# Layer normalisation by TensorE and VectorE without GpSimd, and another order of ScalarE's tasks in the scan

## What was changed

In normalise, a matrix `centrer` = identity - averager is made once; TensorE's matmul with it leaves the centred values in PSUM. ScalarE squares from there, and VectorE multiplies the PSUM values by the gain and the reciprocal root in one operation and adds the offset in another. GpSimd has no part. The leads of the stages change, and the zeros at the edges of the scratch tensor are stored after the loads. In the scan ScalarE's list of tasks has `front` (the decays) last.

```diff
-        xc = sb("xc_ln", [C, RING, SL])
-        pm = [... psum_tensor(f"pm{i}", [P, SL], F32)) for i in range(NM)]
+        px = [... psum_tensor(f"px{i}", [P, SL], F32)) for i in range(NX)]   # NX = 4, as NM was
...
 @block.sync
+                sp.dma_start(one[:, :], d["ident"][0:C, 0:C]).then_inc(ln_const, 16)
...
+                over_slices(sp, (0, load))
                 sp.wait_ge(ln_set, 1)
                 sp.dma_start(xn[:, :, 0:HALO] ..., zero[:, :, :]).then_inc(halo, 16)
                 sp.dma_start(xn[:, :, HALO + L:] ..., zero[:, :, :]).then_inc(halo, 16)
-                over_slices(sp, (0, load))
...
 @block.vector
+                nc.vector.tensor_tensor(centrer[:, :], one[:, :], averager[:, :], ALU.subtract).then_inc(centrer_made, 1)
...
-                def centre(b, s):
-                    dve.wait_ge(mean_ready, NS * b + s + 1)
-                    dve.wait_ge(added, NS * b + s + 1)
-                    after(dve, scaled, NS * b + s - RING + 1)
-                    nc.vector.tensor_tensor(xc[:, r, :], x1[:, r, :], pm[s % NM][0:C, :], ALU.subtract).then_inc(centred, 1)
-                def gain(b, s):
-                    nc.vector.tensor_scalar(xo[:, r, :], xs[:, r, :], lng[:, 0:1], lng[:, 1:2], ALU.mult, ALU.add).then_inc(affine, 1)
-                over_slices(dve, (4, add), (3, centre), (0, gain))
+                def scale(b, s):
+                    dve.wait_ge(rs_ready, NS * b + s + 1)
+                    after(dve, affine, NS * b + s - RING + 1)
+                    nc.vector.scalar_tensor_tensor(xs[:, r, :], px[s % NX][0:C, :], lng[:, 0:1], rs[:, r, :],
+                                                   ALU.mult, ALU.mult).then_inc(scaled, 1)
+                def shift(b, s):
+                    nc.vector.tensor_scalar(xo[:, r, :], xs[:, r, :], lng[:, 1:2], None, ALU.add).then_inc(affine, 1)
+                over_slices(dve, (5, add), (1, scale), (0, shift))
 @block.tensor
-                    after(pe, centred, NS * b + s - NM + 1)
-                    nc.tensor.matmul(pm[s % NM][0:C, :], averager[:, :], x1[:, s % RING, :], start=True, stop=True).then_inc(mean_ready, 1)
+                    after(pe, scaled, NS * b + s - NX + 1)
+                    nc.tensor.matmul(px[s % NX][0:C, :], centrer[:, :], x1[:, s % RING, :], start=True, stop=True).then_inc(centred, 1)
...
-                over_slices(pe, (2, mean), (0, variance))
+                over_slices(pe, (3, centre), (1, variance))
 @block.scalar
-                    nc.scalar.activation(sq[:, s % RING, :], xc[:, s % RING, :], ACT.Square).then_inc(squared, 1)
+                    nc.scalar.activation(sq[:, s % RING, :], px[s % NX][0:C, :], ACT.Square).then_inc(squared, 1)
...
-                over_slices(act, (4, square), (3, invert), (0, store))
+                over_slices(act, (4, square), (2, invert), (0, store))
-            @block.gpsimd
-                    nc.gpsimd.tensor_tensor(xs[:, r, :], xc[:, r, :], rs[:, r, :], ALU.mult).then_inc(scaled, 1)
-                over_slices(pool, (0, scale))
...
 # in scan
-                run(act, ("back", back), ("front", front), ("prep", prep), ("conv", conv))
+                run(act, ("back", back), ("prep", prep), ("conv", conv), ("front", front))
```

More of the change, by code:

```diff
@@ L520, in normalise @@
     RING = 8
-    NM = 4
+    NX = 4
     with ExitStack() as ctx:
@@ L529, in normalise @@
         averager = sb("averager", [C, C])
+        one = sb("one", [C, C])
+        centrer = sb("centrer", [C, C])
         lng = sb("lng", [C, 2])
@@ L541, in normalise @@
         xo = sb("xo", [C, RING, SL])
-        pm = [ctx.enter_context(nc.psum_tensor(f"pm{i}", [P, SL], F32)) for i in range(NM)]
-        pv = [ctx.enter_context(nc.psum_tensor(f"pv{i}", [P, SL], F32)) for i in range(NM)]
+        px = [ctx.enter_context(nc.psum_tensor(f"px{i}", [P, SL], F32)) for i in range(NX)]
+        pv = [ctx.enter_context(nc.psum_tensor(f"pv{i}", [P, SL], F32)) for i in range(NX)]
         ln_const = sem("ln_const")
         ln_set = sem("ln_set")
+        centrer_made = sem("centrer_made")
         loaded = [sem(f"ln_loaded{i}") for i in range(RING)]
@@ L549, in normalise @@
         added = sem("added")
-        mean_ready = sem("mean_ready")
         centred = sem("centred")
@@ L563, in _ @@
                 sp.dma_start(averager[:, :], d["averager"]).then_inc(ln_const, 16)
+                sp.dma_start(one[:, :], d["ident"][0:C, 0:C]).then_inc(ln_const, 16)
                 sp.dma_start(lng[:, 0:1], d["ln_g"].unsqueeze(1)).then_inc(ln_const, 16)
                 sp.dma_start(lng[:, 1:2], d["ln_b"].unsqueeze(1)).then_inc(ln_const, 16)
-                sp.wait_ge(ln_set, 1)
-                sp.dma_start(xn[:, :, 0:HALO].rearrange("b c t -> c b t"), zero[:, :, :]).then_inc(halo, 16)
-                sp.dma_start(xn[:, :, HALO + L:].rearrange("b c t -> c b t"), zero[:, :, :]).then_inc(halo, 16)
                 def load(b, s):
@@ L577, in _ @@
                 over_slices(sp, (0, load))
+                sp.wait_ge(ln_set, 1)
+                sp.dma_start(xn[:, :, 0:HALO].rearrange("b c t -> c b t"), zero[:, :, :]).then_inc(halo, 16)
+                sp.dma_start(xn[:, :, HALO + L:].rearrange("b c t -> c b t"), zero[:, :, :]).then_inc(halo, 16)
                 sp.wait_ge(halo, 32)
@@ L585, in _ @@
                 nc.vector.memset(zero[:, :, :], 0.0).then_inc(ln_set, 1)
-                dve.wait_ge(ln_const, 48)
+                dve.wait_ge(ln_const, 64)
+                nc.vector.tensor_tensor(centrer[:, :], one[:, :], averager[:, :], ALU.subtract).then_inc(centrer_made, 1)
                 def add(b, s):
@@ L590, in add @@
                     dve.wait_ge(loaded[r], 32 * (NS // RING * b + s // RING + 1))
-                    after(dve, mean_ready, NS * b + s - RING + 1)
+                    after(dve, centred, NS * b + s - RING + 1)
                     nc.vector.scalar_tensor_tensor(x1[:, r, :], h_in[:, r, :], gate[:, bass.ds(b, 1)], x_in[:, r, :],
                                                    ALU.mult, ALU.add).then_inc(added, 1)
-                def centre(b, s):
+                def scale(b, s):
                     r = s % RING
-                    dve.wait_ge(mean_ready, NS * b + s + 1)
-                    dve.wait_ge(added, NS * b + s + 1)
-                    after(dve, scaled, NS * b + s - RING + 1)
-                    nc.vector.tensor_tensor(xc[:, r, :], x1[:, r, :], pm[s % NM][0:C, :], ALU.subtract).then_inc(centred, 1)
-                def gain(b, s):
+                    dve.wait_ge(rs_ready, NS * b + s + 1)
[3 more added lines that the diff above has]
+                def shift(b, s):
                     r = s % RING
@@ L608, in gain, with centre @@
                     after(dve, stored[r], 16 * (NS // RING * b + s // RING))
-                    nc.vector.tensor_scalar(xo[:, r, :], xs[:, r, :], lng[:, 0:1], lng[:, 1:2], ALU.mult, ALU.add).then_inc(affine, 1)
-                over_slices(dve, (4, add), (3, centre), (0, gain))
+                    nc.vector.tensor_scalar(xo[:, r, :], xs[:, r, :], lng[:, 1:2], None, ALU.add).then_inc(affine, 1)
+                over_slices(dve, (5, add), (1, scale), (0, shift))
             @block.tensor
             def _(pe):
-                pe.wait_ge(ln_const, 48)
-                def mean(b, s):
+                pe.wait_ge(centrer_made, 1)
+                def centre(b, s):
                     pe.wait_ge(added, NS * b + s + 1)
-                    after(pe, centred, NS * b + s - NM + 1)
-                    nc.tensor.matmul(pm[s % NM][0:C, :], averager[:, :], x1[:, s % RING, :], start=True, stop=True).then_inc(mean_ready, 1)
+                    after(pe, scaled, NS * b + s - NX + 1)
+                    nc.tensor.matmul(px[s % NX][0:C, :], centrer[:, :], x1[:, s % RING, :], start=True, stop=True).then_inc(centred, 1)
                 def variance(b, s):
                     pe.wait_ge(squared, NS * b + s + 1)
-                    after(pe, ln_ready, NS * b + s - NM + 1)
-                    nc.tensor.matmul(pv[s % NM][0:C, :], averager[:, :], sq[:, s % RING, :], start=True, stop=True).then_inc(var_ready, 1)
-                over_slices(pe, (2, mean), (0, variance))
+                    after(pe, ln_ready, NS * b + s - NX + 1)
+                    nc.tensor.matmul(pv[s % NX][0:C, :], averager[:, :], sq[:, s % RING, :], start=True, stop=True).then_inc(var_ready, 1)
+                over_slices(pe, (3, centre), (1, variance))
             @block.scalar
@@ L645, in invert @@
                     after(act, rs_ready, NS * b + s - RING + 1)
-                    nc.scalar.activation(ln[:, r, :], pv[s % NM][0:C, :], ACT.Ln, bias=eps[:, 0:1]).then_inc(ln_ready, 1)
+                    nc.scalar.activation(ln[:, r, :], pv[s % NX][0:C, :], ACT.Ln, bias=eps[:, 0:1]).then_inc(ln_ready, 1)
                     after(act, scaled, NS * b + s - RING + 1)
```

## The program it belongs to

```python
x = residual + gamma * (h * a)                  # end of the convolution block
mu = x.mean(channels); var = x.var(channels)    # for each of 8 x 4096 positions
xn = (x - mu) * rsqrt(var + 1e-05) * ln_g + ln_b
# mixer, forward and backward over the 4096 positions, 192 inner channels, 16 states:
x  = silu(causal_conv(xn @ W_in_x))
dt = softplus(proj_dt @ W_dt + b_dt)
h  = exp(dt * A) * h + dt * B * x               # the scan, step by step
y  = sum_over_states(h * C) + x * D
out = (y * silu(z)) @ W_out
```

## Baseline

| what | value |
|---|---|
| profiled execution, time / span | 6072.92 us / 6071.1 us |
| busy: PE, DVE, ACT, POOL (whole span) | 4711.1, 5288.1, 3204.5, 5088.1 us |
| 2000 to 3000 us (scan), busy: PE, DVE, ACT, POOL | 762.63, 988.69, 570.63, 982.60 us |
| 700 to 750 us (normalise), busy: PE, DVE, ACT, POOL | 39.71, 41.87, 37.16, 28.82 us |
| 700 to 750 us, DMA share, rate | 0.80, 228 GB/s |
| last 171 us (output), DMA share, rate | 0.99, 276 GB/s |

### One profiled run, no edit

One profiled execution on the slowest core, in us unless ns is written; L12 is line 12 of the kernel. 1 busy time (PEld: TensorE's weight loads), 2 busy tenths in 40 slices (PEclk: granted clock), 3 DMA queues, 4 the chain that ended last, 5 costly groups with the idle time before them and its releaser, 6 DMA issues. The chain is left out here.

```text
span 6071.1 us, 73617 instructions
## 1 busy us (share of the span) xinstructions
PE 4711.1 (78%) x17230; PEld 1200.4 (20%) x17230; DVE 5288.1 (87%) x3523; ACT 3204.5 (53%) x5159; POOL 5088.1 (84%) x2405
## 2 busy tenths in 40 slices
PE   7998757777777777777777777777777777777788
PEld 6775211111111111111111111111111111111122
DVE  3223749999999999999999999999999999999943
ACT  1224645555555555555555555555555555555533
POOL 0000349999999999999999999999999999999965
PEclk9999876666676666666666666666666666666689
DMA  1002755555555555555555555555555555555599
GB/s 35 28 28 67 213 152 183 184 183 183 184 184 184 184 184 182 182 181 181 182 181 181 182 183 184 184 184 183 182 182 184 184 184 182 183 183 182 182 260 274
DMA packets 351020, 1048.25 MB, mean 173 GB/s; under 512 B 66820, under 2 KB 101430, under 8 KB 300556
## 3 DMA queue, kind: packets, MB, share of 16 engines
q1 hardware_dynamic: 336652, 1022.72, 53.2%
q10 hardware_dynamic: 14336, 25.17, 1.3%
HBM read 836.01 MB, written 211.63 MB: 173 GB/s over the span
## 5 line engine op out<-in xcount | busy, mean ns | idle before, releaser
L1259 POOL TENSOR_TENSOR hc<-hring,c_rep 128x1024 f32<-128x1024 f32 x1541 | 3597.5, 2361 | 18.9 <-DVE hring L1222 13.6
L1222 DVE TENSOR_TENSOR_SCAN hring<-decay,carry,u_ps 128x1024 f32<-128x1024 f32 x1221 | 2827.7, 2333 | 44.3 <-POOL hc L1259 44.3
L1029 PE MATMUL u_ps<-stack_b,w_spread 48*128 48x512 bf16 x2442 | 1053.8, 523 | 908.0 <-DVE hring L1222 904.0
L1116 ACT ACTIVATE decay<-dt_rep,w_a 128x1024 f32<-128x1024 f32 x1222 | 1399.5, 1147 | 675.2 <-DVE hring L1222 662.4
L1204 DVE TENSOR_TENSOR u_ps<-u_ps,u_rep 128x1024 f32<-128x1024 f32 x1221 | 1471.5, 1205 | 68.3 <-DMA u_rep<-u_scr 56.4
L1047 PE MATMUL y_ps<-hc,w_gather 128*32 128x512 f32 x6144 | 1212.4, 874 | 0.0
L1116 ACT ACTIVATE u_ps<-dt_rep,w_a 128x1024 f32<-128x1024 f32 x322 | 360.0, 1118 | 1360.7 <-DVE hring L1222 1360.7
L1246 POOL TENSOR_TENSOR drive_p<-u_rep,b_rep 128x1024 f32<-128x1024 f32 x322 | 760.2, 2361 | 11.1 <-DMA u_rep<-u_scr 11.1
L1222 DVE TENSOR_TENSOR_SCAN hring<-u_ps,carry,drive_p 128x1024 f32<-128x1024 f32 x321 | 751.3, 2341 | 11.6 <-ACT decay L1116 11.6
L666 POOL TENSOR_TENSOR xs<-xc_ln,rs 96x512 f32<-96x512 f32 x64 | 90.3, 1411 | 701.9 <-ACT rs L650 684.2
L1029 PEld LDWEIGHTS u_ps<-stack_b,w_spread 48*128 48x128 bf16 x2442 | 147.4, 101 | 2407.3 <-DVE hring L1222 2004.4
(11 more groups left out here) (108 smaller groups left out, 3966.9 us busy)
## 6 DMA issues: line engine op xcount, KB each, us to landing
dt_rep<-dt_scr SPq DMA_DIRECT2D x194, 1024.0 KB, 5.8
u_rep<-u_scr SPq DMA_DIRECT2D x194, 1024.0 KB, 7.7
c_rep<-bc_scr SPq DMA_DIRECT2D x260, 512.0 KB, 4.0
b_rep<-bc_scr SPq DMA_DIRECT2D x130, 512.0 KB, 4.2
xn<-xn_scr SPq DMA_DIRECT2D x132, 384.0 KB, 5.4
y_scr<-y_sb SPq DMA_DIRECT2D x768, 64.0 KB, 1.6
xn<-xn_scr SPq DMA_DIRECT2D x132, 256.0 KB, 4.7
dt_scr<-dt_sb SPq DMA_DIRECT2D x260, 128.0 KB, 2.1
```

The lines of the kernel that those rows point to most:

```text
L1029: mm = nc.tensor.matmul(u_ps[nv % NSLOT][:, sl], w["spread"][:, q, :], upper(stack_b[drv][:, sl]), start=True, stop=True)
L1116: nc.scalar.activation(to[:, :], dt_rep[r][:, b, :], ACT.Exp, scale=w["a"][:, col:col + 1]).then_inc(decay_ready, 1)
L1222: nc.vector.tensor_tensor_scan(hring[nv % NHR][:, ::step], factor[:, ::step], term[:, ::step], carry[:, drv, nv:nv + 1], ALU.mult, ALU.add ...
L1259: nc.gpsimd.tensor_tensor(hc[nv % NHC][:, :], hring[nv % NHR][:, :], c_rep[q][:, :], ALU.mult).then_inc(c_applied, 1)
```

## Timing with the edit

Faster: a run takes 1.7% less time than it did.

The kernel after takes 5968.48 us (median of 4, 5965.65 to 5971.92) against 6071.51 us for the kernel before run beside it: 103 us less, ratio 0.9832, 95% interval 0.9815 to 0.985.

A forecast was written before the change was run, and what follows sets the result against it. The prediction took VectorE and GpSimd, both nearly full and waiting for each other, to bound the scan, and a four-bank PSUM loop with DMA nearing full in normalise. 6072 - 53 - 23 = 5996 us; it predicted 5998, range 5980 to 6026.

The forecast's parts named there:

- 53 from the scan: Scan: of 55.9 us of VectorE waits for GpSimd's late hc, nearly all should go, taken as 53 us.
- 23 from normalisation: Normalise: 2.56 us a slice falls to an estimated 2.2 us, 0.36 x 64 = 23 us less.
- ScalarE's copies, put ahead of its decays, run in its idle time: Scan: copies fill ScalarE's wait of up to 5.5 us, so soft is early; GpSimd's wait was about 1.15 us a pass.
- the 11.6 us put down to ScalarE's decay: Scan: VectorE's wait put down to ScalarE, 11.6 us, follows in the next scan but one and looks like GpSimd's lateness.
- the 55.9 us: Scan: VectorE's waits of 44.3 us and 11.6 us together, which should nearly all go.
- VectorE's work: Normalise: VectorE's three operations fall from 2334 ns to about 740 + 700 + 540 = 1980 ns.
- transfers near full would hold the stage back: Normalise: the DMA share of 0.80 rises towards full; 2.2 us a slice estimated.
- the loop over the four PSUM banks: Normalise: centre, variance, logarithm, exponential and scale close a loop of some 4.3 us for two slices.
- GpSimd stretches VectorE's operations: Normalise: some VectorE operations are stretched while GpSimd works; adds end in 740 ns in undisturbed slices.
- The way to be slower: Scan: ScalarE waits for TensorE before a copy, one decay a pass 2 us late, 128 us, about 6124 us; slower 0.04.

## Afterwards

### Why the forecast had the direction and not the size

The forecast was 74 to 76 us less: 53 from the scan and 23 from normalisation make 76 and give 5996 us, and the 5998 us named in the end are 2 us off this sum for no stated reason. The kernel after measured 5968.48 against 6071.51 us, 103 us less. The main cause of the outcome is the scan: with ScalarE's new order alone the kernel took 5997.59 us in place of 6070.96, 73.4 us less, and this is the price of a wait of GpSimd's. In the scan GpSimd waited about 1.15 us in each of the 64 passes, 73.1 us in all, for soft (a part of the softplus, which its first sum of a pass reads), which ScalarE made only after it had stood up to 5.5 us for a PSUM slot.

- **That ScalarE's copies, put ahead of its decays, run in its idle time, and that GpSimd's wait goes:** this held. Soft ends before GpSimd asks for it, and the wait is gone from the trace. Moving only the copies of the convolution ahead, which leaves soft where it was, gave 6072.08 us against 6070.96: nothing. Letting GpSimd ask one step later, with ScalarE untouched, gave 66.0 us less. So it is this one wait, and not the order in itself.
- **That the 11.6 us put down to ScalarE's decay are GpSimd's lateness too:** this held. They went with the others when ScalarE's order alone was changed, and also when ScalarE's order stayed and GpSimd asked one step later. That they come two scans after VectorE's first wait was misread: in the timeline they stand before the very next scan.
- **The failed step: the scan's size.** The forecast took the 55.9 us that the profile shows as VectorE's idle time before its scans as all there was to win, and put 53 us into the sum. The scan got 72.1 us shorter from its first to its last operation. VectorE's idle column said 0.87 us a pass because it leaves out the overlap of two operations, 0.09 us lost at every wait, and a whole third wait shorter than it; from start to start VectorE lost 1.11 us in the pass looked at and 71.4 us in the whole scan. The same loss stands in full on GpSimd: from 2000 to 3000 us it was busy 982.6 us and waited 16.0 us for soft, together 998.6 of 1000, so with that wait it set the pace, although VectorE, which waited for it, was busier (988.7 us). That wait was 73.1 us in the scan, and 72.1 came back. After the change VectorE's starts are no longer late (0.1 us in the whole scan), so VectorE's own work left no more to win.
- **Normalisation, 2.56 to 2.2 us a slice, 23 us:** the direction was right, the term too small. With the new normalisation alone the kernel took 6040.88 us against 6070.96, 30.1 us less. The slices went from 2.513 to 2.113 us, 0.40 in place of 0.36 and 25.2 us over 63 of them, and 6.1 us came from the start, which the sum had left out: the first add starts 3.5 us earlier (at 639.9 us in place of 643.4), as soon as the first load of x has landed. That this load landed earlier because it no longer stands behind the stores of zeros is likely, but no run changed this alone. Of the gain, 1.4 us is given back before the first scan. VectorE's work came out as forecast, 1960 ns against 1980, in part by luck: the scale took 746 ns, not 700, and the offset 473, not 540.
- **That transfers near full would hold the stage back:** this was wrong as a limit. Their share rose to 0.91, but with a third of the transfers left out the slices stayed at 2.113 us. That the loop over the four PSUM banks sets the pace, as the forecast had it, was not shown: it takes 4.48 us for two slices in one stretch of 2.24 us a slice, but TensorE and ScalarE are busy 62 and 61 us of 70 beside it.
- **That GpSimd stretches VectorE's operations:** a GpSimd multiply put back beside the new stage took the offset from 473 to 866 ns, but made the stage only 1.8 us longer (one execution), because VectorE had as much time in waits. In the new flow this stretch of the offset is therefore worth little. In the old flow VectorE's adds lost 20 us to GpSimd's multiply. How the 0.40 us a slice divide between fewer waits on GpSimd in the chain and these shorter operations was not taken apart.
- **The way to be slower, a decay 2 us late each pass:** it did not happen. ScalarE does wait for TensorE now (up to 3.4 us before one of its copies), but none of VectorE's starts from 2000 to 3000 us is late.

### What to carry to other kernels

When two engines that feed each other are both about 98% busy or more, look for the one whose waits have a cause outside the pair, and add its waits to its busy time: here that gave 998.6 us of 1000, and the wait (73.1 us) priced the change (72.1 us) where the idle time of the busier engine (55.9 us) did not. Check the price against what the other engine's starts come late (here 71.4 us), as about that is the most that can come back. Idle columns undercount a dependency that is late by little: compare start to start with undisturbed neighbours before a sum rests on them. An engine that stands in order for a late event should do first what another full engine will ask for, and if its order can't change, let the other ask one step later.

### What the runs showed that was not expected

- VectorE's records overlap by about 0.09 us (a scan 128 x 1024 is recorded with 2.33 us and followed after 2.25), so a stretch with short waits can show 1000.00 us busy of 1000, as the kernel with GpSimd's sum one step later did from 2000 to 3000 us.
- Contention with GpSimd depends on where the two meet: a multiply beside the new stage left the add at 737 ns and made the offset 866 ns, while GpSimd's multiply of before had made the adds of 670 to 740 us 1209 ns in the mean, against 741 after.
- From the start of the last scan to the end, with the same code for the output stage in all kernels, it took between 272.9 and 280.4 us, a spread larger than some effects looked for here.
